# Splits of expert matrices at the end of ScalarE's step, and one power ahead of a gather on GpSimd

### What does this kernel compute?

```python
x = x + attn(layernorm(x), Wi, Wf, Wg, g_norm_weight, Wo)      # gated scan over the sequence
# stage two: 4 experts, each token goes to the one of its class (the matrices are ctx[e])
for e in range(4):
    g = silu(h @ ctx[e].T); u = h @ ctx[e].T; y = (g * u) @ ctx[e].T
    out = where(expert_ids == e, y, out)
x = x + out
# stage three: 8 experts, top 2 of a softmax, weighted
probs = softmax(x3 @ gate_w); gate_score, gate_idx = top_k(probs, 2)
h = gelu(x3 @ fc1_w[e] + fc1_b[e]); y = h @ fc2_w[e] + fc2_b[e]
out = sum over the token's two experts of score * alpha[e] * y
```

### What does the change do?

Two reorderings; no operation is added or removed. On ScalarE, `high_weights(j - 2)` for j from 2 to 15 moves from ahead of the cast of hidden_T to the end of the step, behind the norm of x2, where the last two already stood; it has the same waits as before. On GpSimd, the power of the last group, `second_exp(4)`, moves from behind the gather at the start of step 3 of stage three to the end of step 2, behind the scatter `add3(1)`.

```diff
@@ gpsimd, stage three
             for j in range(NB3 + 1):
                 if j + 3 < NB3:
                     gather3(j + 3)
-                if j == 3:
-                    second_exp(4)
                 if j in PLACES3:
                     place(*PLACES3[j])
                 if j == 1:
...
                 if j >= 1:
                     add3(j - 1)
+                if j == 2:
+                    second_exp(4)
@@ scalar, stage two
                 if j + 1 < NB2:
                     turn_in2(j + 1)
-                if 2 <= j < 2 * E3:
-                    high_weights(j - 2)
                 if j < NB2:
                     act.wait_ge(ht2_done, j + 1)
...
-                if 2 * E3 <= j < 2 + 2 * E3:
-
-                    act.wait_ge(w_lo, j - 2)
+                if 2 <= j < 2 + 2 * E3:
+                    if j >= 2 * E3:
+                        act.wait_ge(w_lo, j - 2)
                     high_weights(j - 2)
```

### Where does the old version spend its time?

One profiled execution on the slowest core, in us unless ns is written; L12 is line 12 of the kernel. 1 busy time (PEld: TensorE's weight loads), 2 busy tenths in 40 slices (PEclk: granted clock), 3 DMA queues, 4 the chain that ended last, 5 costly groups with the idle time before them and its releaser, 6 DMA issues. The chain is left out here.

```text
span 654.6 us, 10555 instructions
## 1 busy us (share of the span) xinstructions
PE 585.7 (89%) x3073; PEld 376.6 (58%) x3073; DVE 444.1 (68%) x878; ACT 338.7 (52%) x544; POOL 252.6 (39%) x256
## 2 busy tenths in 40 slices
PE   3887998999998899998789879898999999999981
PEld 2765877877886656665446445454545555555530
DVE  6898588788889567888569855665455655565540
ACT  4645756756665166775456535353445444444530
POOL 3020112111113144458558666573444444434421
PEclk9998999999899899999979989999999999999996
DMA  8864644853304847889979367676554554455432
GB/s 314 330 240 142 255 161 172 312 182 140 130 13 136 311 154 260 290 287 186 205 201 275 117 164 97 140 154 127 98 88 93 97 97 79 84 96 91 77 44 32
DMA packets 41717, 105.91 MB, mean 162 GB/s; under 512 B 11968, under 2 KB 12096, under 8 KB 36544
## 3 DMA queue, kind: packets, MB, share of 16 engines
q1 hardware_dynamic: 25440, 55.10, 28.3%
q0 software_dynamic: 14208, 35.46, 25.0%
q10 hardware_dynamic: 2016, 14.68, 6.0%
HBM read 75.60 MB, written 29.62 MB: 161 GB/s over the span
## 5 line engine op out<-in xcount | busy, mean ns | idle before, releaser
L677 POOL DMA_INDIRECT out_rows<-y_rows,slot_row_of_block x39 | 62.2, 1595 | 117.5 <-PE bank L885 43.5
L1889 DVE SCALAR_TENSOR_TENSOR hidden_T<-hidden,scales_i,hidden_T 128x512 f16<-128x512 f32 x39 | 29.4, 753 | 84.7 <-ACT hidden_T L1245 84.7
L1239 ACT ACTIVATE hidden<-bank,fc_bias_of_block,undo 128x128 f32<-128x128 f32 x156 | 58.7, 456 | 48.6 <-PE bank L885 46.3
L722 PE MATMUL bank<-x_norm_T,attn_w 128*128 128x512 f32 x192 | 76.0, 396 | 7.7 <-DVE scan_state L1317 4.8
L723 PE MATMUL bank<-x_norm_T,attn_w 128*128 128x512 f32 x192 | 74.8, 390 | 0.0
L724 PE MATMUL bank<-x_norm_T,attn_w 128*128 128x512 f32 x192 | 74.8, 389 | 0.0
L1186 ACT ACTIVATE x_T<-bank 128x512 f16<-128x512 f32 x39 | 23.3, 597 | 83.5 <-PE bank L885 83.5
L722 PE MATMUL bank<-expert_w,hidden_T 128*128 x156 | 59.7, 383 | 6.0 <-DVE y_rows L1882 5.9
L724 PE MATMUL bank<-expert_w,hidden_T 128*128 x156 | 59.9, 384 | 0.0
L723 PE MATMUL bank<-expert_w,hidden_T 128*128 x156 | 59.8, 383 | 0.0
L722 PE MATMUL bank<-expert_w,x_T 128*128 x156 | 59.5, 381 | 0.0
(11 more groups left out here) (290 smaller groups left out, 1387.0 us busy)
## 6 DMA issues: line engine op xcount, KB each, us to landing
to_measure<-in_expert_w ACTq DMA_DIRECT2D x14, 1024.0 KB, 5.2
raw<-in_expert_w SPq DMA_DIRECT2D x10, 1024.0 KB, 7.4
x_rows_dram<-x_norm SPq DMA_DIRECT2D x27, 256.0 KB, 2.5
ctx_stage<-in_expert_w SPq DMA_DIRECT2D x6, 1024.0 KB, 8.6
attn_raw<-in_ctxT SPq DMA_DIRECT2D x4, 1024.0 KB, 13.0
x_residual<-in_x SPq DMA_DIRECT2D x16, 256.0 KB, 3.5
x_rows_dram<-x_residual SPq DMA_DIRECT2D x16, 256.0 KB, 3.8
x_norm<-in_x SPq DMA_DIRECT2D x3, 1024.0 KB, 6.4
```

The source lines that it names most:

```text
L677: pool.indirect_dma_start(out=out, out_offset=bass.IndirectOffsetOnAxis(ap=cols[:, j, 1:2], axis=0), in_=yb[:, j % 3, :], in_offset=None, ...
L722: pe.matmul(dst, lhs_lo, rhs[0], start=(n == 0), stop=False)
L1239: act.activation(hg[:, part], ps_ht[:, part], ACT.Gelu, bias=b1j[:, j % 2, c:c + 1], scale=undo[:, 0:1]).then_inc(hg_done, 1)
L1889: dve.scalar_tensor_tensor(hgT[:, 1, :], hg[:, :], h_scale, hgT[:, 0, :], ALU.mult, ALU.subtract).then_inc(hgT_lo, 1)
```

### What were the times without the change?

| | us |
|---|---|
| median of 3 runs | 657.28 |
| lowest, highest | 654.61, 659.91 |
| the profiled execution | 656.27 |
| its span in the trace | 654.6 |
| PE busy | 585.7 (89%) |
| DVE busy | 444.1 (68%) |
| ACT busy | 338.7 (52%) |
| POOL busy | 252.6 (39%) |

### What was predicted before the run?

TensorE was taken to set the pace in stage two. The terms summed as 657.3 - 6 (late step) - 1 (power) + 0.8 (full DMA queues) = 651.1 us; the prediction was 651.2 us, range 647 to 656.5.

### Did it help?

The edit saved 0.53% of the run time.

| | before | after |
|---|---|---|
| median of 20 runs each, us | 656.84 | 654.52 |
| lowest, highest | 653.13, 661.38 | 647.81, 658.77 |
| the profiled execution | 656.27 | 654.56 |
| its span | 654.6 | 652.8 |

The ratio of the times, fast runs against fast runs, is 0.9947, 95% interval 0.9925 to 0.997: 3.5 us faster (2.0 to 4.9). I had forecast 651.2 us against the 657.3 known then, 6.1 us faster. The time is inside the range of 647 to 656.5; the gain was too large by 2.6 us.

A forecast was written before the change was run, and what follows sets the result against it.

The forecast's parts named there:

- Ordinary steps keep their length.: Stage two: the moved split ends at 298.7, before the SiLU at 298.95, so ordinary steps stay at 7.3 us.
- The cast behind the late matrix costs one step 6 us.: Stage two, one step: the cast waits behind a split waiting 6.8 us for its matrix; moving the split saves 6 us.
- I take 0.5 to 1 us back for the full DMA queues.: Stage two: the next load starts 6 to 7 us earlier into full DMA queues, returning 0.5 to 1 us.
- The power ahead of the gather gains 1.0 us.: Stage three, GpSimd: ahead of one 1.02 us gather, the power ends 1.0 us sooner, and TensorE gains that.

### Why the time came within the range and the gain was forecast too high

The main cause of the measured 3.5 us (0.9947, 0.9925 to 0.997) is in two parts, as the traces have it. In stage two, the cast of hidden_T, which VectorE and TensorE wait for, no longer stands behind a weight split that waits for a matrix landing late. The eight steps around it (from the SiLU of step 10 to that of step 18) took 73.62 and 74.03 us in two kernels with the old place of the splits and 71.79 and 70.87 in two with the new one: 2.5 us by the means. In stage three, the gap between two scatters (the transfers that bring the results of blocks 1 and 2 to the output) in the chain that set the end fell from 8.8 us (six kernels with the old place of the power) to 7.32 (both kernels with the new one): 1.5 us. Together 4.0, inside the interval of the measured gain. How the gain divides is less sure than the sum, as the last paragraph of this section says.

**"Ordinary steps keep their length."** Right. With the split in what had been idle time, ScalarE waited 0.21 us ahead of each ordinary SiLU in place of 2.10, and the ten steps ahead of those eight took as long as before: 68.77 us from SiLU 0 to SiLU 10 against 68.78. With loads cut to a quarter, where no matrix landed more than 0.5 us late, the new place was worth 0.77 us of the eight steps.

**"The cast behind the late matrix costs one step 6 us."** The path was right: the split's wait fell from 6.80 to 0.50 us, TensorE's wait for the routing masks, which VectorE makes behind it, from 6.60 to 0.79, and the step from 16.75 to 10.44 us, 6.3 less. Not all of that is waiting. Behind the long wait the kernel before ran at half clock, with products 0.43 us apart instead of 0.22, which cost some 2.6 us (an estimate from the starts and lengths of the slow matmuls); the new kernel had no half clock in this step. That the number fits so well is partly luck. The other two profiles have 14.98 us for this step (old place, power moved alone) and 13.24 (new place, splits moved alone), so the saving is 4.0 us by the means. And two misses of the forecast cancelled: the masks were ready 4.8 us after the transposes of hidden that open the step, not 6.9, and then TensorE waited 1.82 us for a gather of which the forecast had nothing. In the kernel before this gather was late too: it took 14.7 us and landed at 329.9, just ahead of the masks at 330.42, so the long wait had hidden it. Loads issued 5 to 6 us later gave the place more weight, as the reason asks: 4.7 us between the two orders by the times, and 4.3 us of stage two by the traces, though the two profiled executions as a whole differ by only 1.4 us.

**"I take 0.5 to 1 us back for the full DMA queues."** This is the step that failed, a term mis-sized. Against the kernel before, the full change kept 1.8 us over the eight steps of the 6.3 saved in one of them, so 4.5 came back; by the means of two profiles each it is 2.5 of 4.0, so 1.5. Of the 4.5, 2.5 lie in the step behind the late one, 9.79 us instead of an ordinary 7.31. There TensorE waited 2.32 us for a gather. What this gather ran beside stands in the timelines and the view of DMA issues (its last field is us from issue to landing). In the kernel before:

```profile
324.32 1.00 POOL L586 DMA_INDIRECT x_rows<-x_rows_dram,row_of_slot  x1 [2.22 <-DVE x_rows L1650]
329.01 0.43 SPq L491 DMA_DIRECT2D ctx_stage<-in_expert_w  x1
x_rows<-x_rows_dram,row_of_slot POOLq DMA_INDIRECT x1, 10.8
ctx_stage<-in_expert_w SPq DMA_DIRECT2D x1, 1024.0 KB, 12.3
```

and in the kernel after:

```profile
326.07 0.71 SPq L491 DMA_DIRECT2D ctx_stage<-in_expert_w  x1
326.28 1.00 POOL L586 DMA_INDIRECT x_rows<-x_rows_dram,row_of_slot  x1 [1.12 <-DVE x_rows L1648]
ctx_stage<-in_expert_w SPq DMA_DIRECT2D x1, 1024.0 KB, 16.4
x_rows<-x_rows_dram,row_of_slot POOLq DMA_INDIRECT x1, 14.6
```

The earlier end of the slow step let the next 1 MB load start just ahead of the gather instead of 4.7 us behind it. The gather then took 14.6 us instead of 10.8; with the splits moved alone it took 14.2, again just behind the load, and with the power moved alone 11.3, with the load 5.6 us behind. The prediction had named this earlier load and had given it too small a price.

The other 2.0 us of the 4.5 lie one step ahead of the late matrix. Behind a gather wait of 2.38 us the granted clock of the new kernel was 0.63 for 4 us, and a product took 0.63 us where it takes 0.38. The kernel before had a like wait, 2.08 us, and kept its clock, as did the power moved alone with 2.51. This loss isn't shown to come from the change. In the windows view of the kernel after (stretch: us, busy of each engine, granted clock, DMA share, GB/s):

```profile
308.00:312.00 4.00, 1.62 (x15) 0.99 (x13) 2.40 (x3) 1.89 (x3) 3.30 (x4) 1.00 1.16 322
312.00:316.00 4.00, 4.00 (x18) 1.60 (x16) 0.66 (x1) 1.02 (x1) 2.54 (x2) 0.63 1.12 130
```

A clock of 0.63 is a mean over levels of 1.2 and 2.4 GHz. The Trainium skill, TensorE: Matmul & The Clock Gate, in its Part 1 on the clock gate, says that the rate passed to the array follows how busy the array has been recently. The trace agrees in that the slow matmuls came behind a wait; why a wait of 2.51 us elsewhere was followed by none is not shown.

That the matrix loads slow the other transfers was measured. With the loads of 13 matrices cut from 1 MB to 256 KB and nothing else changed, the kernel was 7.9 us faster (0.9881) and the same eight steps 7.75 us shorter, with no half clock in them. The gather that feeds the late step landed in 7.5 us there, and in 8.6 with the splits at the end too, against 12.9 to 14.8 in the four kernels with full loads at their usual time; the gather before it gained less (13.9 and 10.1 against 12.5 to 15.0). So the late matrix is one face of the crowd: at the new place of the splits TensorE waited 7.2 and 6.9 us for gathers in the eight steps, at the old one 4.0 and 5.4, and with light loads at the new place 3.7. This agrees with the Trainium skill, DMA: Bandwidth & Descriptors, "Issuing engines are not separate DMA queues": transfers from SyncE and GpSimd run on the same 16 engines and interleave.

**"The power ahead of the gather gains 1.0 us."** The place was right, the size a little low and the path told too narrowly. The forecast read it as a wait of TensorE behind VectorE's shares, 3.21 us behind 3.85. But those waits vary from profile to profile whatever the place of the power: TensorE's was 1.4 to 3.4 us in the six kernels with the old place, 1.3 in the kernel after and 4.1 with the power moved alone. What is steady is the gap between the scatters, since the power stood in the chain of power, shares, places and scatter. The gather's 1.0 us and its issue now run beside VectorE's shares, which gives 1.5 us. With the power moved alone the kernel took 659.64 us against 662.36 (ratio 0.9935, 0.9893 to 0.9978). That all of the 1.5 us reaches the end is argued from the chain and not shown by itself.

**What stays open.** With the splits moved alone the kernel took 663.6 us, ratio 1.0003 (0.9961 to 1.0045). That doesn't exclude the 2.5 us of the traces, which would be 0.9962, but leaves it at the interval's edge, and the power alone measured more than its 1.5 us. The shares of the two parts rest on the traces, one profile for each kernel; the times alone would give the power most or all of it, and that rival isn't excluded for the unchanged loads. Only with the loads issued later did the times show the place of the splits by themselves (0.997, 0.9931 to 1.0008, against 1.0041, 1.0 to 1.0083).

### What carries over to other kernels?

In an in-order queue, put work that waits on a large transfer behind work that others wait for, if the idle time at the end of the step can hold it; count it as worth something only in the steps where the transfer is late. If the transfers are late because the DMA engines are full, expect a good part of the gain to return as waits for other transfers, and read the sum over several steps, not the one step that is mended. For a small operation, look whether it stands in the chain that sets the end: its worth is read from the gap between two links of that chain, which here was the same to 0.1 us in all profiles with the same order while the waits around it changed by up to 3 us. A long wait of TensorE can cost more than its length, as the half clock behind the wait of 6.60 us did.

### What did the runs show that I had not expected?

- Loads of 1 MB issued 5 to 6 us later cost only 0.41% with the old order (1.0 to 1.0083), though 25 to 60 us were expected: the slowest landed in 12.2 us instead of 20.1. When a load is issued matters to how long it takes, beside how large it is. The waits were spread over eight short ones, and no half clock followed any of them in the eight steps.
- Loads cut to a quarter still left gather waits of up to 1.6 us for TensorE, four of them.
- From SiLU 18 to the end of the span the eight profiles took between 280.1 us (the kernel after) and 287.5 (late loads, splits at the end); the kernel before took 282.0, light loads with the order of before 287.3, with no order by the place of the splits. This is as large as the effects studied, so a whole profile can't be used to tell the kernels apart.
